# A decoder layer on one core: another order of the work before and after the loop, and zeros multiplied in fewer places

### Which function is being tuned?

```python
def attn(x):                               # linear attention with exponential features, 2 heads
    q, k, v = heads(x @ Wq), heads(x @ Wk), heads(x @ Wv)
    qp, kp = phi(q * scale), phi(k * scale)   # exp(x.omega - |x|^2/2 - max)/sqrt(m) + eps
    attn = causal_sum(qp, kp, v) / (causal_sum(qp, kp, 1) + eps)
    h = layernorm(x + attn @ Wo, eps=1e6)
    return relu(h @ W1 + b1) @ W2 + b2

def xattn(q, ctx):                         # retention: decayed causal scores, no softmax
    qh, kh, vh = xpos(q @ Wq), xpos(ctx @ Wk, inverse), ctx @ Wv
    return ((qh @ kh.T) * decay_mask) @ vh

def ffn(x):                                # gated recurrence over the 128 sequences
    for xt in x:                           # xt is 64 x 128
        f, i = sigmoid(xt @ wf.T + c @ uf.T + bf), sigmoid(xt @ wi.T + c @ ui.T + bi)
        c = f * c + i * tanh(xt @ wc.T + c @ uc.T + bc)
    return tanh(x @ wo.T + c @ uo.T + bo)  # every token needs the last state

x = layernorm(x + attn(x)); x = layernorm(x + xattn(x, ctx)); x = layernorm(x + ffn(x))
```

### What was edited?

Before and behind the loop the lists of all five engines get another order. The loop bodies keep theirs. The zeros go from 28 to 13 before the loop and from 30 to 12 behind it. A few waits are dropped or put in another place, where the order makes them redundant or needed: the two omega products share one semaphore, the retention output waits for its values, and the second normalisation no longer waits for the copy of the block before. The core of TensorE's part:

```diff
-            keep_warm(GATE[:, 0:4 * P], 4)
+            keep_warm(GATE[:, 0:4 * P], 3)
             omega_product1()
             omega_product0()
+            value_product0()
             value_product1()
-            value_product0()
-            keep_warm(GATE[:, 0:4 * P], 2)
             project_z1(0)
             project_vqk1(0)
             project_vqk0(0)
             project_z0(0)
-            keep_warm(GATE[:, 0:4 * P], 8)
-            turn_features1(0)
+            keep_warm(GATE[:, 0:4 * P], 6)
             pe.wait_ge(bias0_v, 1)
             project_vqk0(1)
+            turn_features1(0)
             turn_features0(0)
             project_z1(1)
             attention_scores0(0)
             attention_scores1(0)
             project_vqk1(1)
+            pe.wait_ge(aw_v, 1)
+            project_z0(1)
             attend0(0)
             attend1(0)
-            project_z0(1)
             beta_part()
-            keep_warm(GATE[:, 0:4 * P], 7)
+            keep_warm(GATE[:, 0:4 * P], 2)
+            pe.wait_ge(bias0_v, 2)
+            project_vqk0(2)
+            turn_features0(1)
             turn_features1(1)
             project_z1(2)
-            keep_warm(GATE[:, 0:4 * P], 2)
-            turn_features0(1)
             turn_u(0)
-            keep_warm(GATE[:, 0:4 * P], 1)
...
             first_layer1(0)
-            project_vqk0(2)
-            keep_warm(GATE[:, 0:4 * P], 1)
+            keep_warm(GATE[:, 0:4 * P], 2)
             pe.wait_ge(relu23_a, 1)
             project_z0(2)
...
-            keep_warm(GATE[:, 0:4 * P], 3)
+            turn_features1(2)
             turn_u(1)
-            turn_features1(2)
+            project_z1(3)
...
             step1_gates(29)
-            pe.wait_ge(relu23_a, NB)
-            keep_warm(bank[2][:], 1)
             retention_output(30)
             keys(31)
-            keep_warm(bank[2][:], 2)
             step2_cand(29)
             step2_gates(29)
-            retained_values(31)
-            keep_warm(bank[2][:], 1)
+            pe.wait_ge(relu23_a, NB)
+            keep_warm(bank[2][:], 2)
             pe.wait_ge(k_a, 32)
             turn_x1(31)
-            keep_warm(bank[2][:], 1)
             step3_cand(29)
             step3_gates(29)
             pe.wait_ge(x1hi_a, 32)
             turn_x2(30)
-            keep_warm(bank[2][:], 1)
             queries(31)
-            keep_warm(bank[2][:], 1)
+            retained_values(31)
             gates_of_x_lo(30)
             gates_of_x(30)
             step0_cand(30)
             step0_gates(30)
             retention_scores(31)
-            keep_warm(bank[2][:], 4)
             step1_cand(30)
             step1_gates(30)
             retention_output(31)
-            keep_warm(bank[2][:], 4)
+            keep_warm(bank[2][:], 2)
             step2_cand(30)
             step2_gates(30)
-            keep_warm(bank[2][:], 6)
+            keep_warm(bank[2][:], 4)
             step3_cand(30)
             step3_gates(30)
             turn_x2(31)
-            keep_warm(bank[2][:], 5)
+            keep_warm(bank[2][:], 3)
             gates_of_x_lo(31)
             gates_of_x(31)
             step0_cand(31)
             step0_gates(31)
-            tokens4()
-            keep_warm(bank[2][:], 2)
+            tokens2()
             step1_cand(31)
             step1_gates(31)
-            tokens2()
+            tokens3()
+            keep_warm(bank[2][:], 1)
             step2_cand(31)
             step2_gates(31)
-            tokens1()
-            keep_warm(bank[2][:], 2)
+            tokens0()
             step3_cand(31)
             step3_gates(31)
-            tokens0()
+            tokens1()
             out_bias_row()
             state_direct0()
             state_direct1()
             state_direct2()
             state_sum()
-            tokens3()
+            tokens4()
```

More of the change, by code:

```diff
@@ L354, in _ @@
             load_x_mlp(24)
-            load_x_attn(25)
             load_xT(27)
             load_x_mlp(25)
+            load_x_attn(25)
+            load_x_attn(26)
             load_ctx(24)
-            load_x_mlp(26)
-            load_x_attn(26)
+            load_ctx(25)
             load_xT(28)
             load_x_attn(27)
-            load_ctx(25)
+            load_x_mlp(26)
             load_x_mlp(27)
+            load_ctx(26)
+            load_x_attn(28)
             load_xT(29)
-            load_x_attn(28)
-            load_ctx(26)
+            load_ctx(27)
             load_x_attn(29)
+            load_x_mlp(28)
             load_xT(30)
-            load_x_mlp(28)
-            load_ctx(27)
+            load_x_mlp(29)
+            load_ctx(28)
             load_xT(31)
-            load_ctx(28)
-            load_x_mlp(29)
             load_x_attn(30)
+            load_ctx(29)
             load_x_attn(31)
-            load_ctx(29)
             load_x_mlp(30)
             load_ctx(30)
+            load_ctx(31)
             load_x_mlp(31)
-            load_ctx(31)
             def store(n):
@@ L849, in _ @@
             attention_scores1(2)
+            pe.wait_ge(k_a, 1)
+            turn_x1(0)
             project_vqk1(3)
@@ L918, in _ @@
             project_vqk1(5)
+            pe.wait_ge(aw_v, 5)
+            retained_values(2)
             attend0(4)
@@ L1022, in _ @@
             gates_of_x(24)
+            pe.wait_ge(relu23_a, 27)
+            project_z0(28)
             step0_cand(24)
@@ L1583, in _ @@
             first_layer_high()
-            squares1(1)
+            rq_high()
             keep_values0(1)
             keep_values1(1)
+            squares1(1)
+            rk_high()
             x_high(2)
+            features0_q(1)
+            features0_k(1)
             features1_q(1)
             features1_k(1)
-            features0_q(1)
-            features0_k(1)
+            keep_features0(1)
             keep_features1(1)
-            keep_features0(1)
             n_high(0)
+            relu01(0)
+            squares1(2)
             ctx_high(0)
-            relu01(0)
             keep_values1(2)
-            squares1(2)
+            squares0(2)
             relu23(0)
-            squares0(2)
             keep_values0(2)
+            gate_w_high()
             features1_q(2)
@@ L1633, in _ @@
             keep_x1T(1)
-            keep_values1(4)
+            squares1(4)
             keep_rv(1)
             keep_x2T(0)
-            squares1(4)
+            keep_values1(4)
             x2_high(0)
             relu23(2)
+            ctx_high(2)
+            keep_values0(4)
+            features1_q(4)
             squares0(4)
-            features1_q(4)
-            keep_values0(4)
+            x_high(5)
             features1_k(4)
@@ L1694, in _ @@
             relu01(25)
+            tanh_cand2(22)
             tanh_in2(22)
+            x1_high(24)
             tanh_forget2(22)
-            x1_high(24)
-            tanh_cand2(22)
             keep_x1T(24)
-            keep_values1(27)
+            squares1(27)
             keep_rv(24)
-            keep_x2T(23)
-            squares1(27)
             tanh_cand3(22)
             tanh_in3(22)
+            keep_x2T(23)
+            x2_high(23)
+            keep_values1(27)
+            relu23(25)
             tanh_forget3(22)
-            x2_high(23)
-            relu23(25)
-            squares0(27)
-            x_high(28)
             ctx_high(25)
             keep_values0(27)
+            squares0(27)
             features1_q(27)
-            n_high(26)
+            features1_k(27)
             tanh_in0(23)
@@ L1721, in _ @@
             tanh_in1(23)
+            n_high(26)
             tanh_forget1(23)
             tanh_cand1(23)
+            keep_features1(27)
             keep_features0(27)
-            keep_features1(27)
             keep_keys(25)
+            tanh_cand2(23)
             tanh_in2(23)
-            tanh_cand2(23)
             tanh_forget2(23)
+            x1_high(25)
             relu01(26)
+            keep_x1T(25)
+            keep_rv(25)
+            keep_values1(28)
             squares1(28)
-            keep_rv(25)
-            keep_x1T(25)
-            keep_values1(28)
-            x1_high(25)
+            keep_x2T(24)
             tanh_in3(23)
+            tanh_cand3(23)
             tanh_forget3(23)
-            tanh_cand3(23)
+            x2_high(24)
             relu23(26)
-            keep_x2T(24)
-            x2_high(24)
+            squares0(28)
             keep_values0(28)
-            squares0(28)
-            x_high(29)
+            features1_q(28)
             ctx_high(26)
@@ L1801, in _ @@
             keep_values1(30)
-            tanh_cand3(25)
+            keep_rv(27)
+            squares1(30)
             tanh_in3(25)
@@ L1806, in _ @@
             x2_high(26)
+            tanh_cand3(25)
             relu23(28)
+            squares0(30)
+            keep_values0(30)
+            x_high(31)
             ctx_high(28)
-            squares0(30)
             features1_q(30)
-            keep_values0(30)
```

(180 more changed lines are left out.)

498 lines of the change are left out of this document (235 added, 263 removed).

### What did one profiled run look like?

The page is one execution under the profiler, slowest core; times in us unless marked ns, Lnnn a source line. Parts: engine busy times, 40 slices in busy tenths (PEclk is TensorE's granted clock), DMA queues, the critical chain, the costliest instruction groups (busy, mean ns, idle before and its releaser), DMA issues.

```text
span 527.0 us, 18007 instructions
## 1 busy us (share of the span) xinstructions
PE 506.0 (96%) x6172; PEld 446.7 (85%) x6172; DVE 448.8 (85%) x1851; ACT 440.1 (84%) x1392; POOL 322.4 (61%) x586
## 2 busy tenths in 40 slices
PE   8999999999999999999999999999999999999990
PEld 5778889999999999999999999999888888876780
DVE  3669899989999999998999998998888899864697
ACT  4687889999998998999999899998888888753597
POOL 1247576667666666666666666765656666671386
PEclk9999999999999999999999999999999999999996
DMA  5101111110111111111011111110111101100034
GB/s 199 52 22 42 42 43 42 41 39 23 39 40 40 40 40 40 40 40 35 25 39 40 40 40 40 30 45 25 52 42 42 33 11 34 32 2 2 18 143 160
DMA packets 21643, 23.60 MB, mean 45 GB/s; under 512 B 2401, under 2 KB 19426, under 8 KB 21474
## 3 DMA queue, kind: packets, MB, share of 16 engines
q1 hardware_dynamic: 21602, 23.08, 14.1%
HBM read 18.88 MB, written 4.19 MB: 44 GB/s over the span
## 4 chain that ended last, share of the span: by engine, by line
PE 81%; ACT 8%; DVE 5%; issue 1%; DMA 1%; POOL 1%; SPq 0%; POOLq 0%; DVEq 0%
PE gate_banks L416 9%; PE bank L409 8%; PE bank L411 7%; PE bank L410 7%; PE banks L531 5%; PE banks L541 5%; PE gate_banks L737 4%; PE banks L656 3%; PE bank L423 3%; PE bank L578 3%; PE bank L585 3%; PE banks L664 3%; PE bank L592 3%; ACT x_all L1955 2%; PE bank L672 2%; PE banks L423 2%
## 5 line engine op out<-in xcount | busy, mean ns | idle before, releaser
L416 PE MATMUL gate_banks<-state,gate_u 128*64 128x64 f32 x1536 | 69.9, 225 | 1.1 <-DVE state L2120 0.8
L416 PEld LDWEIGHTS gate_banks<-state,gate_u 128*64 128x64 f32 x1536 | 57.2, 137 | 10.7 <-DVE state L2120 1.9
L409 PE MATMUL bank<-sw_hi,x_lo 128*128 128x512 f32 x128 | 56.7, 443 | 0.0
L410 PE MATMUL bank<-sw_lo,x_hi 128*128 128x512 f32 x128 | 50.7, 396 | 0.0
L411 PE MATMUL bank<-sw_hi,x_hi 128*128 128x512 f32 x128 | 50.7, 396 | 0.0
L2994 POOL TENSOR_TENSOR x_lo<-x2T_all,x_hi 128x256 fp32r<-128x256 f32 x32 | 23.6, 738 | 24.5 <-ACT x_hi L1338 24.5
L1344 ACT ACTIVATE hidden<-bank,b_beta 128x256 f32<-128x256 f32 x64 | 26.8, 472 | 12.3 <-PE bank L411 12.3
L2936 POOL TENSOR_TENSOR x_lo<-xT,x_hi 128x256 fp32r<-128x256 f32 x32 | 23.4, 732 | 20.1 <-ACT x_hi L1370 20.1
L2982 POOL TENSOR_TENSOR x_lo<-x1T,x_hi 128x256 fp32r<-128x256 f32 x32 | 23.3, 728 | 20.3 <-ACT x_hi L1493 14.7
L531 PE MATMUL banks<-wts,hidden 128*64 128x128 f32 x512 | 33.7, 274 | 0.4 <-DVE q_c L2210 0.4
L541 PE MATMUL banks<-wts,hidden 128*64 128x128 f32 x512 | 33.4, 273 | 0.0
(11 more groups left out here) (229 smaller groups left out, 1960.7 us busy)
## 6 DMA issues: line engine op xcount, KB each, us to landing
xT<-x_cols SPq DMA_DIRECT2D x32, 128.0 KB, 2.1
x_mlp<-x_rows SPq DMA_DIRECT2D x32, 128.0 KB, 2.1
x_attn<-x_rows SPq DMA_DIRECT2D x32, 128.0 KB, 2.1
ctxT<-ctx_cols SPq DMA_DIRECT2D x32, 128.0 KB, 2.1
out<-x_all SPq DMA_DIRECT2D x14, 256.0 KB, 2.0
wts<-weights SPq DMA_DIRECT2D x1, 1285.0 KB, 7.2
out<-x_all SPq DMA_DIRECT2D x4, 128.0 KB, 1.7
con<-consts SPq DMA_DIRECT2D x1, 320.0 KB, 4.6
```

The source lines that it names most:

```text
L409: pe.matmul(dst, lhs_lo, rhs_hi, start=start, stop=False, skip_group_check=not start)
L410: pe.matmul(dst, lhs_hi, rhs_lo, start=False, stop=False, skip_group_check=not start)
L416: mm = pe.matmul(gate(g, k)[half, :], gate_u[:, g, half], state[:], start=False, stop=True, skip_group_check=True)
```

### What were the times without the change?

| | |
|---|---|
| median of 3 runs | 529.64 us (529.53 to 529.98) |
| profiled execution | 528.74 us, its span 527.0 us |
| TensorE busy | 506.0 us, 96% of the span |
| VectorE, ScalarE, GpSimd busy | 448.8, 440.1, 322.4 us |
| TensorE's share of the chain that ended last | 81% |
| zeros before the loop | 28 products of 128x512, 1.4 to 32.9 us |
| zeros behind the loop | 30 products of 128x512, 464.9 to 489.4 us |

### Faster or slower?

The kernel needs nearly the same time, 0.44% less.

The changed kernel takes 526.78 us (median of 10 executions, 526.17 to 527.91); beside it the kernel before took 529.54 us. The ratio is 0.9956, 95% interval 0.9944 to 0.9968: 2.3 us faster by the ratio, 2.8 us by the medians. The profiled execution took 527.58 us with a span of 525.8 us. TensorE is busy for 499.2 us instead of 506.0.

A forecast was written before the change was run, and what follows sets the result against it. Before the loop it took TensorE, rarely idle but partly on zeros, as the bound; after it, the recurrence sets the pace. 529.64 - 1.7 - 0.9 - 0.4 = 526.6 us, range 524.2 to 529.4 us.

The forecast's parts named there:

- about half of the 3.5 us of zeros before the loop comes back, 1.7 us: Before the loop: 28 to 13 zeros take away 3.5 us; waits left unfilled keep part, so 1.7 us gain.
- 0.4 us for the reordered blocks 24 to 29: Behind the loop: the new order of blocks 24 to 29 was taken to gain 0.4 us.
- 0.9 us in the recurrence steps behind them: After the loop: long group one step earlier, next ones trimmed, thinner zeros around blocks 30 and 31; 0.9 us gain.
- the middle costs the same, and so does the normalising tail: Middle, 21 of 32 blocks, and tail behind 492 us: same cost, as loop bodies keep their order and the tail is unchanged.
- the clock stays up: Whole kernel: the granted clock was expected to stay up, since the new holes are of a microsecond.
- Half rate in the first microseconds: First microseconds (or last recurrence steps): thinner zeros halve TensorE's speed, doubling some 5 us of products; 532 us; slower: 0.09.
- The sum: Whole kernel: 529.64 less 1.7 before the loop, 0.9 in the recurrence and 0.4 for reordered blocks, 526.6 us.

### Why was the prediction right in its total and wrong in its parts?

**The main cause.** The change is faster because of its new order of TensorE's work in blocks 24 to 31 behind the loop: that stretch takes 94.6 us instead of 96.6. With the old work before the loop and the new work behind it the kernel took 526.49 us against 529.67; with the new work before the loop and the old behind it, 530.40 us. In nine traces of the two kernels and of mixtures of them, the stretch is 94.48 to 94.62 us with the new order (five) and 96.41 to 96.92 us with the old (four). As a time of its own the gain is less clear: with only this stretch reordered, on all five engines, the kernel took 528.59 us against 529.52, ratio 0.9975 (0.9950 to 1.0001); in its profiled execution the granted clock fell behind the stretch.

**Why the order is faster.** Counted from the timelines, TensorE changes between weights of 64 columns and weights of 128 columns 54 times in the old stretch and 44 times in the new one. The idle time that the timelines mark before its products is 1.55 us before and 1.17 us after, so 1.65 us of the 2.03 us is no wait that the trace names, 0.165 us for each of 10 changes. In another pair of traces the marked idle time is as good as equal, 1.34 us with only this stretch reordered and 1.30 us with only the drain behind it reordered, and the stretch is 94.62 us against 96.41. In the changed kernel, one swap of two calls in TensorE's loop body, which adds 42 changes and no product and leaves the other engines alone, raised the time from 526.8 to 534.5 us, by 7.7 us, 0.175 us for each change by the block's time. The kernel before has such a pair behind its values of the retention (L672): the transposes of 128 columns stand between two groups of 64 (timeline of the kernel before).

```profile
374.02 0.60 PE L672 MATMUL bank<-wts,ctxT 128*64 128x128 f32 x8
374.55 0.44 PE L423 MATMUL bank<-con,x 128*128 128x128 f32 x2
374.92 0.57 PE L416 MATMUL gate_banks<-state,gate_u 128*64 128x64 f32 x12
375.42 0.38 PE L409 MATMUL bank<-n_hi,sw_lo 128*128 128x256 f32 x1
```

In the changed kernel the gate products follow the groups of 64 columns directly and the transposes come before the next 128-column product (timeline after):

```profile
376.13 0.61 PE L665 MATMUL banks<-values,attn_w 128*64 128x129 f32 x8
376.57 0.52 PE L415 MATMUL gate_banks<-state,gate_u 128*64 128x64 f32 x12
377.02 0.44 PE L422 MATMUL bank<-con,x 128*128 128x128 f32 x2
377.21 0.36 PE L408 MATMUL bank<-n_hi,sw_lo 128*128 128x256 f32 x1
```

From the start of the group of eight to the product of 128x256 it takes 1.40 us with the pair (374.02 to 375.42) and 1.08 us without it (376.13 to 377.21).

The weight loads show what is different at a change (PEld in the timeline of the kernel before):

```profile
374.92 0.43 PEld L416 LDWEIGHTS gate_banks<-state,gate_u 128*64 128x64 f32 x12 [0.17 <-issue]
375.42 0.19 PEld L409 LDWEIGHTS bank<-n_hi,sw_lo 128*128 128x128 f32 x1
375.53 0.19 PEld L410 LDWEIGHTS bank<-n_lo,sw_hi 128*128 128x128 f32 x1
```

The load at 375.53 us, of the same width as the one before, starts 0.11 us ahead of its product (375.64). The loads at the two changes, 374.92 and 375.42 us, start only with their products (374.92 and 375.42): the load is no longer hidden behind the product before. It is the width that matters here and not that some of these products are transposes: in the kernel before, the next product starts 0.15 us after the last gate product (64 columns), whether it is a transpose or an ordinary product, and a transpose starts 0.24 us after an ordinary 128x512 product of its own width, where another ordinary one starts 0.23 us after it (medians of blocks 9 to 31).

The Trainium skill, page "TensorEngine Tiling (Array Packing)", section Key Properties, says that a change of the tiling mode drains TensorE, while another tile of the same mode does not. The traces here fit that, with 0.17 us a change, if products with 64 columns of weights, each of which writes one half of the 128 output partitions here, count as another mode than those with 128; no row shows the mode itself.

**Step: about half of the 3.5 us of zeros before the loop comes back, 1.7 us.** Wrong; nothing came back. The new work before the loop alone was 0.7 us slower in the median, with an interval that includes no difference (1.0013, 0.9996 to 1.0031). The zeros had stood in real waits: TensorE's named waits in the first blocks went from 0.4 us to 3.1 us when 15 zeros went. From the zeros behind the 12 products of block 0 to its perceptron TensorE now multiplies 9 zeros fewer, and yet this takes 20.14 to 20.20 us in all five traces with the new order against 19.40 to 19.44 us in the five with the old one. The start of block 0 moved as well, but that varies between executions (last section). The prediction read zeros on the chain of waits as time that could be given back; a chain goes through whatever an engine was doing while the true wait ran.

**Step: 0.4 us for the reordered blocks 24 to 29.** The term was set at a fifth of what it measured: the stretch gave 2.0 us. The prediction gave this stretch a small flat sum and did not look at the order of weight shapes, which costs time inside an engine that counts as busy.

**Step: 0.9 us in the recurrence steps behind them.** Right in the trace, 1.06 us (29.28 to 28.22 us), and in the main for the reason given: the group of products that is too long for its step moves one step up and keeps its delay (0.82 us, now 0.77), while the starts behind it are trimmed, the last one from 0.60 us behind its state to 0.05. Most of that is the thinner zeros: in the old order with 12 zeros instead of 30 this stretch took 28.54 us. What was taken for an undelayed start, 0.25 us behind the state, held 0.2 us of zeros, since it is 0.05 us in the changed kernel. Yet thinning the 30 zeros to 12 and changing nothing else left the time at 529.73 us against 529.67, and the whole new drain without the new order ahead of it measured 529.52 against 529.52 us, so this part is shown by stages of traces and not by a time of its own.

**Step: the middle costs the same, and so does the normalising tail.** Right: 14.05 us for each block of the loop in both kernels, and 35.2 us (525.8 - 490.57) from the first product with the last state to the end, against 35.3 us (527.0 - 491.71).

**Step: the clock stays up.** In the profiled execution of the changed kernel it did: the clock reads 1.00 until 514 us, in the tail. The other nine have means of 0.988 to 0.991, which does not settle it, as 0.988 was also the mean of an execution (only the drain behind block 29 was new) whose clock was 0.67 from 488 to 492 us. The reason given, that holes of a microsecond do no harm, is not the whole of it: with the new work before the loop and the old work with its 30 zeros behind it, one execution had the clock at 0.50 from 492 to 496 us, with TensorE busy for 4.00 of 4 us. Half rate in the first microseconds, which the prediction feared for the changed kernel, was there in both kernels, for longer in the traced execution of the changed one.

**The sum** came out at 526.6 against 526.78 us because its errors cancel: behind the loop it had 1.3 us where the traces show 3.09 us, and before the loop 1.7 us where the medians leave a loss of 0.2 us (529.64 - 3.09 + 0.2 is 526.8). That the total fits is luck and does not confirm its terms.

### What carries over to other kernels?

An engine that is busy for 98% of a stretch (94.56 of 96.60 us) can still be made faster by order alone. On TensorE, put products with weights of the same width next to each other: a change between 64 and 128 columns cost 0.17 us here, and one pair of calls the wrong way round in a loop of 21 blocks cost 7.7 us in 527. Zeros (or any filler) on the chain of waits are worth only what is left when the wait that they fill is taken away; look for the input that the next real product needs before counting them as gain. When two ends of a kernel change together, time each end alone, because opposite errors hide in the sum.

### What did the runs show of the hardware?

**The moment of full rate at the start varies from execution to execution.** The spacing of 128x512 products shows it: 0.43 us, then 0.23 us. With the same list before the loop, full rate came at 8.9 us in the profiled execution of the kernel before (timeline),

```profile
8.02 0.63 PE L410 MATMUL bank<-sw_lo,x_hi 128*128 128x512 f32 x1
8.45 0.63 PE L411 MATMUL bank<-sw_hi,x_hi 128*128 128x512 f32 x1
8.87 0.45 PE L409 MATMUL bank<-sw_hi,x_lo 128*128 128x512 f32 x1
9.16 0.39 PE L410 MATMUL bank<-sw_lo,x_hi 128*128 128x512 f32 x1
```

but at 11.1 us with all of the changed kernel's work behind the loop and before 7.0 us with only its drain behind block 29, and neither can reach back to the start. In the profiled execution of the changed kernel all 12 products of block 0 ran at half rate, the last from 11.7 us; with its list before the loop and the old one behind it full rate came at 9.8 us. The 12 products took 5.29 us in the changed kernel's trace and 3.44 us in that of the kernel before. They began 0.76 us sooner, and 0.79 us was lost between them and the perceptron of block 0: so the 1.87 us by which that perceptron came late is about what the slower products of this one execution cost (1.85 us). With the old list before the loop it started at 29.24 to 31.68 us (five traces), with the new one at 31.33 to 32.32 us (four). The intervals are read as the 1.2 and the 2.4 GHz level, since 128x128 products started 0.21 us apart at a granted clock of 0.50 and 0.11 us apart at 1.00 in the drain of the mixture with the new list before the loop. The clock column of the table by stage reads 1.00 over the first microseconds, so it does not show this. The Trainium skill, page "TensorE: Matmul & The Clock Gate", section What's actually happening, says that the window the gate goes by runs freely and that the same kernel has more or fewer slow products from run to run; the starts compared here agree.

**The clock can fall around the end of the drain with TensorE busy.** It did in four of the ten traces, at 0.50 somewhere between 488 and 498 us, while the last recurrence steps, the output products (L429, L430) and the bias products between them ran, or just behind them; in the 4 us of the table ahead of each fall TensorE was busy for 3.96 or 4.00 us. Against a trace with the same drain and no fall, the time from the perceptron of block 31 to the end was longer by 3.2 us (new list before the loop, old one behind it), 4.2 us (only blocks 24 to 31 reordered), 1.7 us (only the new drain) and 1.6 us (the changed kernel with ten changes of width more). The last two have the drain of the changed kernel, so that drain is not safe from it. It is no matter of mixed lists alone either: beside these runs the kernel before had three executions of 531.6 to 532.7 us with a mean clock of 0.985, which is the mean of the first of the four. Which stretch of work brings it on, and how much of the medians it makes, stays open. It may be why the new stretch alone gave 0.9 us, the new drain alone nothing, and both together 3.2 us.
